# Set-up of three stages rewritten: scan weights on two queues, attention's first image prepared by halves, router weights first in the experts stage

## The edit

- Scan: the weights of direction `f` stay on the SyncE queue, those of `b` and the constants that are needed later move to the ACT queue, with a semaphore for each direction.
- Attention: the prologue of the first image works in two halves (13 and 12 blocks of 128 tokens), with two PSUM banks and double buffers in turn. x is loaded first, the rotation tables later. The stacking transfers of q are issued by SyncE and those of k by ACT. The leading tiles wait for the first half alone, and the products for v and the turn of the first maxima are made between them.
- Attention, all images: the third sum of squares (a square on ACT and a reduction on DVE) goes; the same value is had from the second sum by two small products on GpSimd.
- Experts: the router's weights, and what the first routing needs, have a semaphore of their own; the 24 small transfers of expert weights move from the ACT queue to the end of SyncE's; the scaling by `ln2` is cut in five.

```diff
+            queue.dma_start(raw_in[k], in_rows).then_inc(w_loaded[k], 16)
+            load(raw_conv[k][:], "conv_w")
+            for r in range(3):
+                load(raw_bc[k][32 * r:32 * r + 32, :], "xproj_w", slice(4, 36))
+            load(raw_dtx[k][:], "xproj_w", slice(0, 4))
+            load(raw_dtw[k][:], "dt_w")
+            load(raw_out[k], "out_w")
+            load(a_log[k][:], "A_log")
+            for t, n in ((conv_b, "conv_b"), (dt_b, "dt_b"), (skip, "D")):
+                queue.dma_start(t[k][:], d[f"L0_attn_{z}_{n}"].rearrange("(p a) -> p a", a=1)).then_inc(w_loaded[k], 16)
+
         with nc.Block() as block:
             @block.sync
             def _(sp):
-                nonlocal wl
-                def load(dst, src):
-                    nonlocal wl
-                    sp.dma_start(dst, src).then_inc(w_loaded, 16)
-                    wl += 16
-
                 def load_g(c):
                     sp.wait_ge(k_w, 2 * c - 2 + K_0)
                     rows, t = slice(c // Q * C, c // Q * C + C), c % Q * N
@@ -605,23 +615,8 @@
                         load_c(w + 1, 3)
 
                 load_g(0)
-                load(ident[:], d["ident"])
-                load(sel[:], d["selectors"][:, 0:S, :])
-                load(part23[:], d["part_signs"])
-                for r in range(2):
-                    load(twice[r * C:r * C + C, :], d["ident"][0:C, 0:C])
-                for k, z in enumerate("fb"):
-                    w = lambda n: d[f"L0_attn_{z}_{n}"]
-                    load(raw_in[k], w("in_w").rearrange("(x p) c -> p x c", x=2))
-                    load(raw_conv[k][:], w("conv_w"))
-                    for r in range(3):
-                        load(raw_bc[k][32 * r:32 * r + 32, :], w("xproj_w")[4:36, :])
-                    load(raw_dtx[k][:], w("xproj_w")[0:4, :])
-                    load(raw_dtw[k][:], w("dt_w"))
-                    load(raw_out[k], w("out_w"))
-                    load(a_log[k][:], w("A_log"))
-                    for t, n in ((conv_b, "conv_b"), (dt_b, "dt_b"), (skip, "D")):
-                        load(t[k][:], w(n).rearrange("(p a) -> p a", a=1))
+                sp.dma_start(ident[:], d["ident"]).then_inc(w_loaded[0], 16)
+                load_weights(sp, 0, "f")
                 load_g(1)
                 sp.wait_ge(su_dve, 1)
                 for b in range(B):
@@ -644,9 +639,8 @@
 
             @block.tensor
             def _(pe):
-                pe.wait_ge(w_loaded, wl)
-
                 for k in range(2):
+                    pe.wait_ge(w_loaded[k], (F_IN, B_IN)[k])
                     pe.wait_ge(su_dve, 6 * k + 7)
                     if k:
                         pe.wait_ge(su_dve, 18)
@@ -804,9 +798,14 @@
             @block.scalar
             def _(act):
                 TABLES = "natural_log_exp_and_others"
+                load_weights(act, 1, "b")
+                act.dma_start(part23[:], d["part_signs"]).then_inc(w_loaded[1], 16)
+                for r in range(2):
+                    act.dma_start(twice[r * C:r * C + C, :], d["ident"][0:C, 0:C]).then_inc(w_loaded[1], 16)
+                act.dma_start(sel[:], d["selectors"][:, 0:S, :]).then_inc(w_loaded[1], 16)
                 act.preload_act_table_set(TABLES)
-                act.wait_ge(w_loaded, wl)
                 for k in range(2):
+                    act.wait_ge(w_loaded[k], (F_IN, B_IN)[k])
                     act.activation(a_exp[k][:], a_log[k][:], ACT.Exp).then_inc(su_act, 1)
                 act.wait_ge(su_dve, 29)
 
...
@@ -1150,7 +1149,11 @@
 
 
     def prep_tasks():
-        return [(f"T{i}", 1) for i in range(NTR)] + [x for g in range(NG) for x in ((f"Q{g}", 1), (f"R{g}", 1))] + [("V0", 1), ("V1", 1)]
+        out = []
+        for half, groups in ((0, range(4)), (1, range(4, NG))):
+            out += [(f"{'TU'[half]}{i}", 1) for i in range(NTR)]
+            out += [x for g in groups for x in ((f"Q{g}", 1), (f"R{g}", 1))]
+        return out + [("V0", 1), ("V1", 1)]
 
     def image_tasks(last):
         out = []
...
+                                    parts[half][QPART[a]][D * h:D * h + D, 0:n]).then_inc(done, 16)
+            else:
+                for kv in range(NKV):
+                    r = (NH + kv) * D
+                    queue.dma_start(KS[par][D * a:D * a + D, kv, t0:t0 + n],
+                                    parts[half][KPART[a]][r:r + D, 0:n]).then_inc(done, 16)
 
         with nc.Block() as block:
             @block.sync
             def _(sp):
-                nonlocal nl
+                for h, (a, z) in enumerate(HALVES):
+                    sp.dma_start(X0[:, a:z, :], h2r[a * P:z * P, :].rearrange("(n p) c -> p n c", p=P)).then_inc(half_in[h], 16)
 
                 def load(dst, src):
-                    nonlocal nl
-                    sp.dma_start(dst, src).then_inc(loaded, 16)
-                    nl += 16
-                load(ident[:], d["ident"])
-                load(identb[:], d["ident_bf16"])
-                load(mask_q[:], d["mask_queries"])
-                load(mask_k[:], d["mask_keys"])
-                load(den_sel[:], d["sum_selector"])
-                load(cos[:], d["rope_cos"])
-                load(sin[:], d["rope_sin"])
+                    sp.dma_start(dst, src).then_inc(weights_in, 16)
                 sp.wait_ge(su_dve, 1)
                 for half in range(2):
                     cols = slice(64 * half, 64 * half + 64)
@@ -1305,23 +1332,16 @@
 
                 def load_x(b):
 
-                    sp.wait_ge(n_dve, b * 3 + 3)
+                    sp.wait_ge(n_dve, b * 2 + 2)
                     sp.dma_start(X0[:], h2r[bass.ds(b * LT, LT), :].rearrange("(n p) c -> p n c", p=P)).then_inc(x_in, 16)
 
                 def stack(gb, par, half):
...
@@ -1352,10 +1372,17 @@
                                 maxima(Task(where, b, f"MT{(j + 1) % NJ}"), par if j < NJ - 1 else 1 - par, (j + 1) % NJ)
                     store(where, b, par, NJ - 1)
 
-                load_x(0)
-                stack(0, 0, 0)
-                stack(0, 0, 1)
+                for half, ng in ((0, 4), (1, NG)):
+                    sp.wait_ge(p_part0, ng)
+                    for a in range(3):
+                        stack_part(sp, 0, half, a, "q", half_stacked[half])
+                    sp.wait_ge(p_part1, ng)
+                    for a in range(3, 5):
+                        stack_part(sp, 0, half, a, "q", half_stacked[half])
+                    sp.wait_ge(p_rest2, ng)
+                    stack_part(sp, 0, half, 5, "q", half_stacked[half])
                 maxima(Task("pro", 0, "MT0"), 0, 0)
+                sp.wait_ge(first_sums, 4)
...
                 for half in range(2):
                     pe.transpose(MI[:, 96 * half:96 * half + 96], raw[:, 0, half, :], ident[0:96, 0:96])
                     pe.transpose(MI[:, 192 + 96 * half:288 + 96 * half], raw[:, 1, half, :], ident[0:96, 0:96])
                     pe.transpose(MI[:, 384 + 32 * half:416 + 32 * half], raw[0:32, 2, half, :], ident[0:32, 0:32])
                 pe.transpose(MI[:, 448:512], raw_o[:], ident[0:C, 0:C]).then_inc(su_pe, 1)
-                pe.wait_ge(su_dve, 6)
 
                 def open_task(t, where):
-                    if where != "pro" or t.r > 0:
-                        pe.wait_ge(mi_r, t.read(0))
+                    pe.wait_ge(mi_r, t.read(0))
+
+                def open_first(t):
+                    if t.w >= 2:
+                        pe.wait_ge(mi_r, PRO_READS[t.w - 1])
+
+                def turn_half(half, i):
+                    t = Task("pro", 0, f"{'TU'[half]}{i}")
+                    open_first(t)
+                    if i == 0:
+                        pe.wait_ge(first_norms, NORMS[half])
+                    for m in range(4 * i, min(4 * i + 4, HALF)):
+                        mm = pe.matmul(pro_bank(t)[C * half:C * half + C, (m - 4 * i) * P:(m - 4 * i + 1) * P], R[:, m, half, :],
+                                       ident[:], start=True, stop=True)
+                    mm.then_inc(mi_w, 1)
+
+                def project_half(g, rot):
+                    half, c0, n = GROUPS[g]
+                    rows = slice(C * half, C * half + C)
+                    t = Task("pro", 0, f"{'QR'[rot]}{g}")
+                    open_first(t)
+                    pe.matmul(pro_bank(t)[0:QROWS, 0:n], w_qk[rows, rot, half, :],
+                              T[rows].rearrange("p m t -> p (m t)")[:, c0:c0 + n], start=True, stop=True).then_inc(mi_w, 1)
+
+                def value(n):
+                    i = n // VCUT
+                    t = Task("pro", 0, f"V{i}")
+                    if n % VCUT == 0:
+                        open_first(t)
+                    half, m = n // HALF, n % HALF
+                    o = (n - VCUT * i) * NKV * D
+                    mm = pe.matmul(pro_bank(t)[:, o:o + NKV * D], T[:, m, :], w_v[:, half, :], start=True, stop=True)
+                    if n % VCUT == VCUT - 1 or n == NB - 1:
```

(295 more changed lines are left out.)

74 lines of the change are left out of this document (39 added, 35 removed).

## The program it belongs to

```python
h = tok(x)                                               # stage 1
h = concat([cls_tok, h])                                 # 8 x 3137 x 64
h = h + mamba_two_directions(layernorm(h))               # stage 2
# ffn(layernorm(h)):
a = rmsnorm(v, ln1_w)                                    # stage 3, per image
q, k, w = a @ wq.T, a @ wk.T, a @ wv.T                   # 4 heads of 16, 2 kv heads
q, k = q*cos + rot(q)*sin, k*cos + rot(k)*sin
v = v + softmax_causal(q @ k.T / 4) @ w @ wo.T
p = softmax(rmsnorm(v, ln2_w) @ router_w.T)              # stage 4
tp, ti = top_k(p, 2)
out = sum_e weight[e] * (silu(f @ w1[e].T) * (f @ w3[e].T)) @ w2[e].T
h = h + v + out
```

## Baseline

| | |
|---|---|
| time, median of 3 runs | 7212.65 us (7212.13 to 7215.85) |
| time of the profiled execution | 7215.6 us |
| its span | 7213.7 us |
| busy: PE, DVE, ACT, POOL | 6401.4, 5645.5, 4058.4, 3119.0 us |
| mean granted TensorE clock | 0.946 of full speed |

### Its profile

One profiled execution on the slowest core, in us unless ns is written; L12 is line 12 of the kernel. 1 busy time (PEld: TensorE's weight loads), 2 busy tenths in 40 slices (PEclk: granted clock), 3 DMA queues, 4 the chain that ended last, 5 costly groups with the idle time before them and its releaser, 6 DMA issues. The chain is left out here.

```text
span 7213.7 us, 112723 instructions
## 1 busy us (share of the span) xinstructions
PE 6401.4 (89%) x32797; PEld 2879.1 (40%) x32797; DVE 5645.5 (78%) x8273; ACT 4058.4 (56%) x6184; POOL 3119.0 (43%) x2209
## 2 busy tenths in 40 slices
PE   7878888888888888885799989898999997999999
PEld 3334444444444444443233333343333333333333
DVE  3338999999999999996678787878878784666766
ACT  4446666666666666662256656565656665445544
POOL 2118888888888888885211120202111100111111
PEclk9989999999999999997699999999999998999999
DMA  7515665556555655554110101101010100000000
GB/s 111 82 37 198 204 200 198 202 192 205 196 200 198 202 193 200 197 197 116 26 24 9 24 10 23 19 19 25 9 24 9 24 4 16 18 18 18 18 20 14
DMA packets 383772, 667.33 MB, mean 93 GB/s; under 512 B 251874, under 2 KB 261802, under 8 KB 382986
## 3 DMA queue, kind: packets, MB, share of 16 engines
q1 hardware_dynamic: 377162, 647.10, 29.7%
q0 software_dynamic: 3840, 12.85, 1.1%
q10 hardware_dynamic: 2176, 0.34, 0.0%
HBM read 591.41 MB, written 38.85 MB: 87 GB/s over the span
## 5 line engine op out<-in xcount | busy, mean ns | idle before, releaser
L1583 ACT ACTIVATE at_E<-at_ST 128x512 f32<-128x512 f32 (+3 forms) x2944 | 1412.6, 550 | 1008.7 <-PE at_ST L1443 703.7
L1690 DVE TENSOR_REDUCE at_pm<-at_MX 128x1 f32<-128x512 f32 (+3 forms) x2912 | 1681.0, 623 | 370.8 <-PE at_MX L1419 245.3
L1028 POOL TENSOR_TENSOR mb_hc<-mb_hs,mb_cs 128x785 f32<-128x785 f32 x1024 | 1746.1, 1716 | 373.0 <-DVE mb_hs L963 339.6
L732 PE MATMUL mb_PY<-mb_hc,mb_ident 128*128 128x512 f32 (+1 forms) x4096 | 1525.2, 508 | 0.0
L1419 PE MATMUL at_MX<-at_KS,at_QS 96*128 96x512 bf16 (+3 forms) x2912 | 1063.2, 372 | 93.2 <-DVE at_pm L1690 62.7
L963 DVE TENSOR_TENSOR_SCAN mb_hs<-mb_dA,mb_carry,mb_PB 128x785 f32<-128x785 f32 x576 | 1065.3, 1849 | 90.7 <-DVE mb_PB L947 30.8
L1443 PE MATMUL at_ST<-at_QS,at_KS 98*128 98x512 bf16 (+3 forms) x3488 | 946.1, 331 | 88.6 <-DMA at_QS<-at_m 73.5
L732 PEld LDWEIGHTS mb_PY<-mb_hc,mb_ident 128*128 128x128 f32 x4096 | 760.8, 197 | 629.1 <-issue 520.9
L947 DVE TENSOR_TENSOR mb_PB<-mb_du,mb_PB 128x785 f32<-128x785 f32 x768 | 737.6, 960 | 80.6 <-PE mb_PB L719 68.8
L1462 PE MATMUL at_PO<-at_E,at_V 128*32 128x512 f32 (+3 forms) x6976 | 720.9, 500 | 11.9 <-ACT at_O L1590 11.7
L864 ACT ACTIVATE mb_dA<-mb_dt,mb_a_neg 128x785 f32<-128x785 f32 x768 | 696.3, 939 | 6.0 <-issue 3.0
(11 more groups left out here) (252 smaller groups left out, 8275.6 us busy)
## 6 DMA issues: line engine op xcount, KB each, us to landing
mb_cs<-scratch_bc_rows SPq DMA_DIRECT2D x512, 785.0 KB, 4.4
mb_bs<-scratch_bc_rows SPq DMA_DIRECT2D x256, 392.5 KB, 4.3
tok_img<-in_x_dram SPq DMA_DIRECT2D x16, 784.0 KB, 13.8
at_QS<-at_parts SPq DMA_DIRECT2D x192, 52.0 KB, 2.2
at_QS<-at_parts SPq DMA_DIRECT2D x192, 48.0 KB, 2.1
at_X<-scratch_h SPq DMA_DIRECT2D x8, 800.0 KB, 6.1
mo_x<-scratch_x SPq DMA_DIRECT2D x50, 128.0 KB, 2.4
mo_h<-scratch_h SPq DMA_DIRECT2D x50, 128.0 KB, 2.5
```

Source lines behind the costliest of these rows:

```text
L732: mm = pe.matmul(PY[:, lo:hi], ident[:], hc[n % KB][:, lo:hi], start=False, stop=n == S - 1, skip_group_check=True)
L1028: pool.tensor_tensor(hc[n % KB][:], hs[n % KB][:], cs[:, n % KB, :], ALU.mult).then_inc(hc_r, 1)
L1583: act.activation(E[(SOFF[j] + e) % 4][:, hh, a:z], ST[ring(par, 2 * (SOFF[j] + e) + hh, 2 * NSI)][:, a:z], ACT.Exp, scale=SC).then_inc(e_r, 1)
L1690: dve.tensor_reduce(pm[:, i % 4, h, c:c + 1], MX[ring(par, TOFF[j] + n, NTI)][:, 0:w], AX.X, ALU.max).then_inc(mx_r, 1)
```

## Expected

The prediction took the kernel, where the change acts, to be bound by the starts of three stages, chains of waits with no engine full. Savings of 60 + 8 + 12 + 4 = 84 us gave 7129 us, range 7108 to 7152.

## Measured

The kernel needs nearly the same time, 0.31% less.

The kernel after takes 7193.85 us (median of 10, 7186.12 to 7198.87) beside 7215.94 us for the kernel before in the same runs: ratio 0.9969, 95% interval 0.996 to 0.9979. It is faster by 0.31%, where 84 us (1.2%) had been forecast.

What follows compares the result with a forecast made beforehand.

Steps and rivals of the forecast that it cites:

- The first image by halves: Attention's first image: leading tiles need only the first half, the first at about 3430 us; loop begins about 60 us earlier.
- The experts stage: Start of the experts: routing starts 12 us earlier, other weights come just in time for the first hidden products; 12 us.
- The scan weights on two queues: Start of the scan: DVE waited until 519.27 for the second direction's last weight; 8 us taken off.
- The loop: Image loop: DVE loses 1.8 us and ACT 1.5 us in seven images, but TensorE holds it; 0 to 8, say 4.
- The way to the other side: Image loop: rearranged GpSimd chain and new semaphores shift it out of step, 12 us in eight images, 7228 us; slower 0.02.

## Review

### Why the prediction was wrong

The forecast was 7129 us, the measured time 7193.85 (7215.94 before). The main cause of the small gain is the order of GpSimd's instructions in the image loop. GpSimd has two duties there: the norm chain (sums, two reciprocal square roots and products that prepare the next image) and the product at_Y, which the output projection on TensorE waits for. Removing the third sum of squares let the whole second half of the norm chain, 8.33 us, be issued ahead of at_Y. With only that order put right, and every operation kept, the changed kernel took 7122.08 us, 71.8 us less (68.9 when each is set against the kernel before in its own runs).

- **The first image by halves, forecast to start the loop about 60 us earlier: right.** From the stage's first memset to the loop's first exponential it took 125.3 us in place of 182.9, 57.5 us less. The first leading tile was put at 3430 us, after DVE's 5.4 us memset, and came at 3430.69. What it waited for was the last of the first half's 36 transfers, which landed at 3430.60 (about 3428 had been forecast); the memset had ended at 3428.21.
- **The experts stage, forecast 12 us, because TensorE need no longer wait for all expert weights: right.** It took 1117.5 us in place of 1130.0, so 12.5 less, and its first hidden product came 12.5 us sooner after the stage's start.
- **The scan weights on two queues, forecast 8 us: too large, and hardly any of it reached the end.** DVE's first work came at 514.61 us in place of 519.27, 4.7 us less. The last weight of the first direction was issued 7.4 us earlier than the last of all had been (510.3 beside 517.6), but was waited for 4.3 us after its issue, not 1.6. The Trainium skill says in "DMA: Bandwidth & Descriptors", section "Issuing engines are not separate DMA queues", that transfers issued by several engines run on the same 16 DMA engines, so that a second issuing engine saves issue time alone; the earlier issue and the longer wait behind it fit that, though no run here separates the second queue from the rest of the change. At the stage's end 0.6 us were left of it, and over kernels with this same set-up the end lies between 3362.2 and 3368.9 us, so a gain of this size can't be read there.
- **The loop, forecast to give 0 to 8 us, say 4, because DVE and ACT lose work while TensorE holds it: this is the step that failed.** The loop took 48.1 us more, 2585.1 in place of 2537.0. The step counted what was removed from DVE and ACT and took GpSimd's two small products (0.24 us each) as free. It didn't ask when the rest of GpSimd's chain would now be issued. The third sum had been a brake with a use: it kept the second reciprocal root, 4.33 us, and the products behind it until at_Y was out. TensorE's wait for at_Y rose from 8.8 to 50.2 us in five images, 8.3 us in each. The four parts add up: 57.5 + 12.5 + 0.6 - 48.1 = 22.5 us, beside 22.4 us between the two profiled executions.
- **The way to the other side was named and priced, but given a chance of 2% to win.** It said that the rearranged GpSimd chain might shift the loop out of step, at 12 us in each of eight images. It did, at 6.9 us in each of the seven images in which a next one is prepared. (Its own price was off by a little too: 8 times 12 are 96 us, which on top of 7129 give 7225 and not 7228.) As a risk to the size of the gain it deserved a term in the sum and a range that reached beyond 7190 us: the diff showed a chain of three pieces becoming one of two, and the steps at which they are issued.

That the order is the cause, and not the early start, is shown from both sides. The old kernel with only the third sum replaced by the two products on GpSimd has the old start and became 58.7 us slower (7271.74 beside 7213.06 us), with the same wait of 8.34 us. The new kernel with the third sum put back in the loop has the early start and a loop of 2530.4 us, no slower than before (2537.0). Nor is it the two products, which the kernel with the order put right has too. And at_Y did not wait for its inputs: the last of them was ready at 3848.09 us, and it started at 3857.73. The Trainium skill states in "PSUM — Partial Sum Buffer", section "Engine vs sequencer instructions", that the queue of GpSimd is strictly first in, first out; the trace agrees, as at_Y, its inputs long ready, starts just as the chain's last product, 1.47 us from 3856.30, ends.

Part of what the order costs comes by the clock, not by the wait. The order cost 65.0 us of loop, 9.3 us in each of seven images. TensorE's idle time ahead of the output projection grew from 0.65 to 8.34 us in the second of them, and by 53.1 us over all seven. Around the end of that idle time the granted clock was at 1.2 GHz (0.51 of full speed over 9 us): the eight products behind it took 1.94 us in place of 1.10, which is 5.9 us in seven images, and in that second image the mean clock of the 30 us that begin about 4 us before them was 0.85, beside 0.96 in the kernel with the order put right. The other 6.0 us of the 65.0 were not traced to an instruction.

Two things stay open. With the order put right the loop is 16.9 us shorter than before; 6.6 us of that are there too when the third sum is put back, with the loop's code of before, and no run says whether that is the shifted start or the scatter between kernels. And the kernel with the sum put back lies 23.0 us above the one with the order put right, where 10.3 us are in the loop. These 10.3 us are the most that 1.8 us on DVE and 1.5 us on ACT in each of seven images can be shown to cost: before attention begins, the two kernels run the same code and are 6.8 us apart already, so a difference of this size is not clear of scatter. The 65.0 us are.

### What to carry to other kernels

Taking a dependence away does more than remove its cost: everything behind it on an in-order engine is issued sooner, and may now stand ahead of something that a critical engine waits for. So for each engine whose program changes, lay its instructions beside the consumers of the loop before pricing the saving; here GpSimd was busy 43% of the time, and yet its order cost 65 us. When work shrinks, keep the places at which it is issued, and move them one at a time.

### What the runs showed that had not been expected

- An idle stretch of 8.34 us on TensorE left it at the lower granted clock (0.51 of full speed): the same eight products took 1.94 us behind it and 1.10 us without it, in five kernels (1.10 in the kernel before, with the order put right and with the third sum put back, 1.94 in the kernel after and in the old one with the third sum replaced). A short wait that repeats in a loop is dearer than its length.
- The profile's page of the kernel after shows nothing of the stall. Its group of at_Y on GpSimd has the same 64.6 us busy as before and only its own waits for the reciprocals, 1484.4 us; the stall stands in TensorE's waits, at the output projection.
- The same code took different times in different kernels: the end of the scan stage lies at 3362.2, 3363.3 and 3368.9 us in three kernels that do not differ up to there, and the loop's code of before took 2537.0 us in one kernel and 2530.4 in another. Gains of a few us in one stage, as the 8 us forecast for the scan, can't be read from one profile of each kernel.
